# Routing tokens to experts: choice from rows before normalisation, three parts, probabilities by way of memory

## The chip, the core and the metric

The kernel runs on one core of a Trainium2 chip. Five engines of that core work side by side and wait for each other on semaphores: TensorE (PE, matmuls and transposes; PEld is its loading of stationary operands), VectorE (DVE), ScalarE (ACT), GpSimd (POOL) and SyncE (SP). The metric is the device time of one execution, in microseconds (us).

## What is computed

A graph layer and then a mixture of eight experts, on 2048 rows of 512 numbers in fp32:

```python
x = x + gnn(layernorm(x), adj, ...)        # quantised weights, then adj @ support
tokens = layernorm(x)                      # 2048 x 512
logits = tokens @ gate_w                   # 2048 x 8
probs = softmax(logits)
expert_idx = argmax(probs)                 # one expert for each token
mask1 = one_hot(expert_idx, 8)
pos = cumsum(mask1, axis=0) - 1            # the token's place in its expert's list
sec_mask = mask1[:, :, None] * one_hot(pos, 640)
expert_input = einsum('tec,td->ecd', sec_mask, tokens)
h = relu(einsum('ecd,edf->ecf', expert_input, w1))
expert_output = einsum('ecf,efd->ecd', h, w2)
out = x + einsum('tec,ecd->td', probs[:, :, None] * sec_mask, expert_output)
```

## The kernel before

The rows are cut into 16 tiles of 128. Nothing is scheduled by a planner: each engine's instructions stand in the order in which its function writes them, and semaphores tie the engines together.

**Stage A** (up to about 73 us) makes the graph layer's support matrix `S`, and three row tiles of `adj @ S` beside it. **Stage B** (to about 193 us) makes the other thirteen. For a row tile `t`, PE's `tile` runs 10 of 16 column tiles of `adj_rows` (two matmuls each), then `gate_in` (four transposes of the tile before this one), then the other six column tiles, then `gate_out` (the eight logits of the tile before, from what ACT copied out of PSUM in `xn1T_copy`). DVE's `post` follows a tile: x1 (the sum with the input, into `x`, line 728), its statistics, ACT's square root (`sd_rows`), four small operations of `rsqrt`, and the normalised row xn into the ring `xn_ring` (line 741). `gate_in` waits for xn. POOL stores each x1 row in `out` and each xn row in `xn_rows` (`rows_dma`). ACT and DVE also split every 512 columns of the incoming fp32 data into a high and a low part (`split_hi`/`split_lo`, `expert_hi`/`expert_lo`) for PE.

**Routing.** DVE's `choose` turns logits into a one-hot `mask`; PE's `choices` turns masks into places within the experts' lists with small bf16 matmuls against `tri` and `ones_b`; DVE's `assign_slots` turns a place into a column (`col_hot`, `tok_by_col`) and a row (`r_hot`); PE's `tokens` multiplies these, so that a table of token numbers by slot stands in PSUM; DVE makes the indices `slot_idx` of it (lines 863 and 864). This is done for tiles 0 to 11 during tiles 13 to 15, and for tiles 12 to 15 after the last one. In `group_b` on DVE:

```python
                    post(t, row_acc[j % 2], j, g)
                    if last and j == 1:
                        choose(slice(0, EARLY), 1)
                    if last and j == 2:
                        assign_slots(slice(0, EARLY), 1)
```

Behind `slot_idx` DVE writes `prob_by_col` (three operations on 768 columns, lines 867 to 869), from which PE makes the probabilities by slot in 16 matmuls (line 1139), and the table of passes `tab_i` (lines 874 to 901). POOL copies three columns of `slot_idx` to `idx_g` and gathers the first expert's rows with three indirect DMAs (line 346). PE turns them (`rows_turned`, line 1149), ACT and DVE copy them out as high and low parts (`xT_copy`), and the first pass may start.

**Stage C** is a loop of passes, one for each expert of up to 320 tokens (and more if one has more than that; the traced run makes eight). A pass is four chunks of `up` (line 1167) and `down` (line 1178) matmuls. `between` the chunks PE turns back the outputs of the last pass (`final`, line 1157) and turns the rows of the next. DVE's `final` (line 929) adds output times probability `p_s` to the residual rows; POOL scatters them (line 401), then in `residual` picks `p_s` from `slot_p` and gathers the next residual rows (line 392), and in `gather` the rows of the pass after next.

## Time and profile before

| what | value |
|---|---|
| median of 3 runs | 673.39 us (672.86 to 673.5) |
| the profiled execution | 675.87 us, its span (first to last instruction) 674.3 us |
| busy, share of the span | PE 89%, DVE 61%, ACT 44%, POOL 16% |
| chain that ended last | PE 82%, DVE 9%, nothing visible ("issue") 4%, ACT 2%, DMA 1% |
| mean granted TensorE clock | 0.962 of full speed |
| stage A, stage B, routing, stage C | to about 73, to 192.6, to 218.9, to 674.3 us |

The time in this document's rows is counted from the start of the span. An instruction's row tells how long it ran; what ended the idle time ahead of it stands in brackets. The chain of waits is followed backwards from the last instruction, so a row in it is one on which the end depended. The span is 1.6 us shorter than the execution's own time, and that execution was 2.5 us slower than the median.

### The profile page before, as it was taken

How to read it: one execution, taken by the hardware profiler on the slowest of the kernel's cores; microseconds unless marked ns; L12 is line 12 of the kernel's file. 1: busy time of each engine (PE TensorE's matmuls, PEld its weight loads, DVE VectorE, ACT ScalarE, POOL GpSimd, SP SyncE). 2: the span in 40 equal slices, each digit the busy share in tenths (PEclk: the TensorE clock that was granted, in tenths of full speed). 3: DMA queues.
4: the chain of work that ended last, by engine and by line, in shares of the span. 5: the costliest groups of instructions: out<-in, count | busy, mean ns of one | idle time of the engine just before them, and what ended most of it. 6: DMA issues, size and time to landing. Idle time of an engine off the chain costs nothing.

```text
span 674.3 us, 13468 instructions
## 1 busy us (share of the span) xinstructions
PE 603.3 (89%) x4232; PEld 562.4 (83%) x4233; DVE 411.3 (61%) x842; ACT 296.9 (44%) x577; POOL 107.1 (16%) x148
## 2 busy tenths in 40 slices
PE   0699999999974899999999999989999999999991
PEld 0477778888864789999999999879999999989990
DVE  6897685666567445665666666546556666656531
ACT  1688363333220345544554544435454544544420
POOL 1000021111112301001400400400130140140021
PEclk9899989999985889999999999999999999999996
DMA  8504485445111534453553555533473375345110
GB/s 337 224 1 170 160 304 196 182 176 187 64 64 28 185 125 145 183 219 136 198 232 153 193 204 200 185 143 136 163 269 146 144 257 199 141 175 204 54 35 35
DMA packets 20311, 110.44 MB, mean 164 GB/s; under 512 B 4285, under 2 KB 4285, under 8 KB 9408
## 3 DMA queue, kind: packets, MB, share of 16 engines
q1 hardware_dynamic: 12528, 89.15, 34.4%
q0 software_dynamic: 7760, 20.99, 9.0%
q8 instruction: 14, 0.23, 0.2%
q14 instruction: 9, 0.07, 0.0%
HBM read 100.29 MB, written 13.63 MB: 169 GB/s over the span
## 4 chain that ended last, share of the span: by engine, by line
PE 82%; DVE 9%; issue 4%; ACT 2%; DMA 1%; POOL 0%; SPq 0%; DVEq 0%; ACTq 0%; POOLq 0%
PE row_acc L1167 30%; PE y_acc L1178 29%; PE row_acc L1058 12%; PE tp L1157 2%; PE y_acc L1005 2%; PE tp L1149 2%; PE y_acc L1052 2%; DVE bn L643 1%; PE row_acc L995 1%; PE tp L1042 1%; ACT hi L432 1%; DVE lo L591 1%; DMA x<-x_rows 1%; PE row_acc L1139 1%; PE tp L1016 1%
## 5 line engine op out<-in xcount | busy, mean ns | idle before, releaser
L1167 PE MATMUL row_acc<-S,hi 128*128 x1024 | 203.1, 295 | 12.7 <-issue 12.1
L1178 PE MATMUL y_acc<-fr,hi 128*128 128x256 f32 (+3 forms) x1024 | 196.3, 288 | 0.0
L1167 PEld LDWEIGHTS row_acc<-S,hi 128*128 128x128 f32 x1024 | 164.7, 193 | 19.4 <-issue 19.1
L747 DVE TENSOR_TENSOR lo<-raw,hi 128x512 fp32r<-128x512 f32 x256 | 165.5, 688 | 2.7
L1178 PEld LDWEIGHTS y_acc<-fr,hi 128*128 128x128 f32 x1024 | 161.0, 190 | 0.0
L1167 PE MATMUL row_acc<-S,lo 128*128 x512 | 148.8, 291 | 0.0
L1178 PE MATMUL y_acc<-fr,lo 128*128 128x256 f32 (+3 forms) x512 | 147.1, 287 | 0.0
L489 ACT ACTIVATE hi<-raw 128x512 fp32r<-128x512 f32 x256 | 146.3, 623 | 0.0
L965 DVE SCALAR_TENSOR_TENSOR fr<-row_acc,fr 128x320 fp32r<-128x320 f32 x128 | 62.7, 490 | 121.4 <-ACT fr L568 121.4
L568 ACT ACTIVATE fr<-row_acc 128x320 fp32r<-128x320 f32 x128 | 56.1, 438 | 158.5 <-PE row_acc L1167 157.8
L1167 PEld LDWEIGHTS row_acc<-S,lo 128*128 128x128 f32 x512 | 98.9, 193 | 0.0
L1178 PEld LDWEIGHTS y_acc<-fr,lo 128*128 128x128 f32 x512 | 97.2, 190 | 0.0
L1058 PE MATMUL row_acc<-S,hi 128*128 128x512 f32 x208 | 84.8, 408 | 0.0
L1058 PE MATMUL row_acc<-S,lo 128*128 128x512 f32 x208 | 82.4, 396 | 0.0
L401 POOL DMA_INDIRECT out_rows<-fb,idx_s x24 | 23.7, 986 | 287.9 <-DVE fb L929 287.3
L591 DVE SCALAR_TENSOR_TENSOR lo<-raw,con,hi 128x512 fp32r<-128x512 f32 x64 | 44.6, 746 | 7.3 <-ACT hi L432 7.1
L536 ACT ACTIVATE S<-tp 128x512 f32 (+3 forms) x27 | 14.2, 527 | 78.2 <-PE tp L1149 78.2
L1058 PEld LDWEIGHTS row_acc<-S,hi 128*128 128x128 f32 x208 | 39.7, 191 | 7.9
L1058 PEld LDWEIGHTS row_acc<-S,lo 128*128 128x128 f32 x208 | 39.7, 191 | 7.8
L432 ACT ACTIVATE hi<-raw,con 128x512 fp32r<-128x512 f32 x64 | 42.0, 712 | 5.6 <-PE y_acc L1005 5.5
L916 DVE TENSOR_TENSOR S<-tp,S 128x512 f32 (+3 forms) x27 | 16.3, 603 | 34.4 <-ACT S L536 34.4
L929 DVE SCALAR_TENSOR_TENSOR fb<-tp,p_s,fb 128x512 f32<-128x512 f32 (+1 forms) x24 | 17.8, 745 | 19.8 <-PE tp L1157 19.7
(168 smaller groups left out, 501.1 us busy)
## 6 DMA issues: line engine op xcount, KB each, us to landing
raw<-experts SPq DMA_DIRECT2D x64, 1024.0 KB, 5.2
raw<-adj_tiles SPq DMA_DIRECT2D x16, 1024.0 KB, 5.1
x<-x_rows SPq DMA_DIRECT2D x4, 1024.0 KB, 9.9
out_rows<-x POOLq DMA_DIRECT2D x16, 256.0 KB, 2.4
xn_rows<-fb POOLq DMA_DIRECT2D x16, 256.0 KB, 2.3
fb<-gnn_weight SPq DMA_DIRECT2D x1, 1024.0 KB, 6.9
fb<-xn_rows,idx_g POOLq DMA_INDIRECT x27, 3.4
fb<-out_rows,idx_s POOLq DMA_INDIRECT x24, 4.3
```

The costliest lines, as they stand in the source:

```text
L401: nc.gpsimd.indirect_dma_start(out=out[:, :], out_offset=bass.IndirectOffsetOnAxis(ap=idx_s[0:n, c:c + 1], axis=0), in_=xres[0:n, c, :], i ...
L432: nc.scalar.activation(piece(hi, slot, j), piece(raw, slot, j), ACT.Copy if scale is None else ACT.Identity, scale=1.0 if scale is None el ...
L489: nc.scalar.activation(piece(hi, slot, j), piece(raw, item % RING, j), ACT.Copy).then_inc(hi_ready, 1)
L568: nc.scalar.activation(h_hi[:, s % 2, :], row_acc[s % 2][:, 0:HALF], ACT.Relu) \
L591: v.scalar_tensor_tensor(out=piece(lo, slot, j), in0=a, scalar=scale, in1=b, op0=ALU.mult, op1=ALU.subtract).then_inc(lo_ready, 1)
L747: v.tensor_tensor(piece(lo, slot, j), piece(raw, item % RING, j), piece(hi, slot, j).bitcast(F32), ALU.subtract).then_inc(lo_ready, 1)
L916: v.tensor_tensor(x_lo, tp[(c + 1) % 2][:, 0:KD * n].rearrange("p (k n) -> p k n", k=KD), x_hi.bitcast(F32), ALU.subtract).then_inc(xt_lo, 1)
L929: v.scalar_tensor_tensor(out=xres[0:n, c, :], in0=tp[c % 2][0:n, :], scalar=p_s[0:n, c:c + 1], in1=xres[0:n, c, :], op0=ALU.mult, op1=ALU. ...
L965: v.scalar_tensor_tensor(out=h_lo[:, s % 2, :], in0=row_acc[s % 2][:, 0:HALF], scalar=0.0, in1=h_hi[:, s % 2, :].bitcast(F32), op0=ALU.max ...
L1058: last = mm(row_acc[j % 2][:], part[:, j, jt * P:(jt + 1) * P], S[:, jt, :], start=(jt == 0 and part is hi), stop=(jt == NT - 1 and part i ...
L1167: last = mm(row_acc[i % 2][:, 0:w], a[:, 0, at:at + P], b(k, w), start=(k == 0 and m == 0), stop=(k == KD - 1 and m == 2))
L1178: last = mm(y_acc[k][:, 0:w], a[:, 1, at:at + P], b[:, i % 2, 0:w], start=False, stop=False, skip_group_check=True)
```

## The change

It touches routing and what feeds it; the matmuls of the three stages stay as they are.

- x1 goes into a ring (`x1_ring`) and xn into `x`. `gate_in` transposes x1 and waits for x1 alone. So that logits of x1 rank the experts as those of xn do, the gate's columns are centred at the start (four more matmuls, one DVE operation); the scale 1/sd is kept for every token (`rs_all`, one more DVE copy a tile) and applied ahead of the exponentials.
- The parts of routing are now tiles 0 to 11, 12 to 14, and 15. `choose` and `assign_slots` of the first stand ahead of `post` of tile 13, those of the second ahead of `post` of tile 15. PE's `choices` and `tokens` are put between the column tiles of 13 and 15; `gate_out` of tile 14 too.
- The last tile has functions of its own, `choose_last` and `assign_last`, with fewer and smaller operations, and `slot_idx` is one operation.
- POOL gathers the first expert's rows straight by `slot_idx`.
- The 16 probability matmuls and their three DVE operations are gone. PE transposes the probabilities once behind `rows_turned`, DVE copies them out, POOL stores them in `prob_rows`, and `residual` gathers them: three more indirect DMAs of 4 bytes a token in each pass. PE's loads from `tab_i` now stand ahead of the first `rows_turned`.

```diff
             def post(t, acc, j, g):
 
                 dve.wait_ge(acc_full, NT + t + 1)
-                xt = x1_row(t)
-                v.scalar_tensor_tensor(out=xt, in0=acc[:], scalar=k_out, in1=xt, op0=ALU.mult,
+                if t is not HEAD:
+                    dve.wait_ge(tp_full, NT + t - RING + 1)
+                    wait_apart(dve, x1_out[j], 16 * g, vec_tick)
+                x1 = x1_ring[:, j, :]
+                v.scalar_tensor_tensor(out=x1, in0=acc[:], scalar=k_out, in1=x_row(t), op0=ALU.mult,
                                        op1=ALU.add).then_inc(x1_ready, 1)
...
+                v.tensor_scalar(x_row(t), x1, mv[:, 0, 0:1], rs[:, 0, 0:1], ALU.subtract, ALU.mult) \
                     .then_inc(xn1_ready, 1)
+                ch.done(v.tensor_copy(rs_all[:, bass.ds(t, 1)], rs[:, 0, 0:1]))
...
+                    if last and j == 1:
+                        choose(PARTS[0], 1)
+                        assign_slots(PARTS[0], 1)
+                    if last and j == 3:
+                        choose(PARTS[1], 2)
+                        assign_slots(PARTS[1], 2)
                     post(t, row_acc[j % 2], j, g)
-                    if last and j == 1:
-                        choose(slice(0, EARLY), 1)
-                    if last and j == 2:
-                        assign_slots(slice(0, EARLY), 1)
...
+            def assign_last(t):
+
+                dve.wait_ge(pos_ready, len(PARTS))
+                dve.wait_ge(mask_ready, len(PARTS))
+                at = pos[:, t:t + 1]
+                ends, steps, inside = (seg_tmp[:, i, :] for i in range(3))
+                ch.then(v.tensor_tensor(inside_e[:], prefix_last, mask[:, t, :], ALU.mult))
+                ch.then(v.tensor_reduce(at, inside_e[:], AX, ALU.add))
...
+            def last_tile(t, j):
+
+                adj_rows(t, j, range(2), False)
+                gate_in(t, (j - 1) % 2, (j - 1) % RING)
+                adj_rows(t, j, range(2, 6), False)
+                gate_out(t)
+                adj_rows(t, j, range(6, 10), False)
+                choices(PARTS[1], 2)
+                tokens(PARTS[0], 1)
+                adj_rows(t, j, range(10, NT), True)
...
-            pool.wait_ge(rows_out, 16 * NT)
-            for j in range(RING):
-                pool.wait_ge(xn_out[j], 16 * (NT // RING))
+            pool.wait_ge(xn_out, 16 * NT)
             pool.wait_ge(idx_ready, 1)
-            nc.gpsimd.tensor_copy(idx_g[:], slot_idx[:, 0:NSEG]).then_inc(staged, 1)
-            pool.wait_ge(staged, 1)
             for c, n in enumerate(SLOT_TILES):
-                gather_dma(c, n)
+                gather_dma(c, n, slot_idx)
...
+                for c, n in enumerate(SLOT_TILES):
+                    nc.gpsimd.indirect_dma_start(
+                        out=p_s[0:n, c:c + 1], out_offset=None, in_=prob_rows[:, :],
+                        in_offset=bass.IndirectOffsetOnAxis(ap=idx_s[0:n, c:c + 1], axis=0),
+                        bounds_check=T - 1, oob_is_err=False).then_inc(x1_in[c], 16)
...
-            choices(slice(EARLY, NT), 2)
+            choices_last(NT - 1)
...
-            tokens(slice(EARLY, NT), 2)
-            pe.wait_ge(prob_ready, 1)
-            for t in range(NT):
-                last = mm(prob_ps, r_hot[:, t, :], prob_by_col[:, t, :, :].rearrange("p j c -> p (j c)"),
-                          start=(t == 0), stop=(t == NT - 1))
-            last.then_inc(prob_done, 1)
+            tokens(PARTS[2], 3)
```

How the order of instructions moves is shown at three places. On DVE, the end of the first `assign_slots` (lines 817 to 822, now 876 to 881) and the `post` that stands behind it. Before:

```order
L817 TENSOR_TENSOR fb<-iota_r,small 128x576 [waits vec_chain]
L820 TENSOR_TENSOR fr<-fb,tok 128x576 [waits vec_chain]
L822 TENSOR_TENSOR fr<-iota_r,small 128x1536
L728 SCALAR_TENSOR_TENSOR x<-row_acc,con,x 128x512 [waits acc_full]
L731 BN_STATS bn<-x 128x6 [waits x1_ready]
```

And in the changed kernel:

```order
L876 TENSOR_TENSOR fb<-iota_r,small 128x576 [waits vec_chain]
L879 TENSOR_TENSOR fr<-fb,tok 128x576 [waits vec_chain]
L881 TENSOR_TENSOR fr<-iota_r,small 128x1536
L752 SCALAR_TENSOR_TENSOR fb<-row_acc,con,x 128x512 [waits x1_out1,acc_full,tp_full]
L755 BN_STATS bn<-fb 128x6 [waits x1_ready]
```

Before, the `post` behind it is that of tile 15; now it is that of tile 13 (the ring's slot 1, `x1_out1`).

On PE, what stands between the last column tile of stage B and the turning of the gathered rows (`y_acc<-gate` are logits, `y_acc<-fr` is `tokens`, `mask,tri` and `mask,ones_b` are `choices` and counts, `row_acc<-S,fr` the probabilities). Before:

```order
L1118 MATMUL y_acc<-fr 128x48 x11
L1042 MATMUL tp<-ident,fb 128x128 [waits xn1_ready]
L1042 MATMUL tp<-ident,fb 128x128 x3
L1052 MATMUL y_acc<-gate,fb 128x8 [waits xn1T_ready]
L1052 MATMUL y_acc<-gate,fb 128x8 x3
L1105 MATMUL y_acc<-mask,tri 128x32 [waits mask_ready]
L1109 MATMUL y_acc<-mask,ones_b 128x32 x12
...
L1118 MATMUL y_acc<-fr 128x48 [waits r_hot_ready,tok_ready]
L1118 MATMUL y_acc<-fr 128x48 x3
L1139 MATMUL row_acc<-S,fr 128x96 [waits prob_ready]
L1139 MATMUL row_acc<-S,fr 128x96 x15
```

And in the changed kernel:

```order
L1196 MATMUL row_acc<-mask,ones_b 128x8 x15
L1102 MATMUL tp<-ident,fb 128x128 [waits x1_ready]
L1102 MATMUL tp<-ident,fb 128x128 x3
L1208 MATMUL y_acc<-fr 128x48 [waits r_hot_ready,tok_ready]
L1208 MATMUL y_acc<-fr 128x48 x2
L1112 MATMUL y_acc<-gate,fb 128x8 [waits xn1T_ready]
L1112 MATMUL y_acc<-gate,fb 128x8 x3
L1201 MATMUL row_acc<-mask,tri 128x8 [waits mask_ready]
L1227 MATMUL row_acc<-mask,ones_b 128x8 x16
L1208 MATMUL y_acc<-fr 128x48 [waits r_hot_ready,tok_ready]
L1318 TENSOR_LOAD tab_i [waits tab_ready]
L1319 TENSOR_LOAD tab_i
```

The transposes wait for x1 in place of xn, one matmul of `choices` and one of `tokens` are left behind the last mask, the probabilities are gone, and the two loads from `tab_i` stand ahead of the turning.

On POOL, the first gather. Before:

```order
L369 COPY idx_g<-slot_idx 128x3 [waits xn_out2,xn_out3,xn_out1,idx_ready,xn_out0,rows_out]
L346 DMA fb<-xn_rows,idx_g 128x512 [waits staged]
L346 DMA fb<-xn_rows,idx_g 128x512
L346 DMA fb<-xn_rows,idx_g 64x512
L374 TENSOR_LOAD tab_i [waits tab_ready]
```

And in the changed kernel:

```order
L363 DMA fb<-xn_rows,slot_idx 128x512 [waits idx_ready,xn_out]
L363 DMA fb<-xn_rows,slot_idx 128x512
L363 DMA fb<-xn_rows,slot_idx 64x512
L387 TENSOR_LOAD tab_i [waits tab_ready]
L387 ISA x2
```

The copy and its wait are gone, and the gather waits for the indices and the stored xn rows itself.

## Rows read from the trace of the kernel before

**Rows 1.** Chain of waits, stage B's end to first pass: start us, us, what.

```profile
192.94 0.67 DVE x L728
...
198.53 1.89 PE y_acc L1052 x8
...
207.07 0.21 DVE slot_idx L864
...
210.18 3.65 PE row_acc L1139 x16
...
218.87 5.16 PE row_acc L1167 x24
```

**Rows 2.** Chain of waits, tile 13 of stage B.

```profile
167.15 4.70 PE row_acc L1058 x20
171.84 0.44 PE tp L1042 x4
...
175.04 0.79 PE y_acc L1052 x8
```

**Rows 3.** Timeline of DVE: start us, us, engine, line, operation, operands, count.

```profile
183.78 0.75 DVE L728 SCALAR_TENSOR_TENSOR x<-row_acc,con,x 128x512 f32<-128x512 f32 x1 [1.13 <-PE row_acc L1058]
...
187.52 0.25 DVE L800 TENSOR_TENSOR key<-y_acc,mask 128x96 f32<-128x96 f32 x1
...
210.04 0.16 DVE L874 COPY cnt<-y_acc 128x8 f32<-128x8 f32 x1
...
213.87 0.20 DVE L901 CAST tab_i<-tab 128x64 int32<-128x64 f32 x1
```

**Rows 4.** Timeline of PE.

```profile
184.42 0.46 PE L1109 MATMUL y_acc<-mask,ones_b 128*128 128x88 bf16 x11
...
193.38 1.50 PE L1118 MATMUL y_acc<-fr 128*128 128x48 f32 x12
...
213.63 1.95 PE L1149 MATMUL tp<-ident,fb 128*128 128x128 f32 x8
```

**Rows 5.** Timeline of ACT: four pieces of expert data, a square root, a copy of transposes.

```profile
177.23 2.18 ACT L489 ACTIVATE hi<-raw 128x512 fp32r<-128x512 f32 x4
...
185.73 0.29 ACT L483 ACTIVATE sd<-mv,con 128x1 f32<-128x1 f32 x1 [4.13 <-DVE mv L733]
...
197.88 0.60 ACT L477 ACTIVATE fb<-tp 128x512 f32<-128x512 f32 x1 [2.79 <-PE tp L1042]
```

**Rows 6.** Stretch: us, busy us of PE, PEld, DVE, ACT, POOL, granted clock, DMA share, GB/s.

```profile
192.60:196.70 4.10, 2.28 (x21) 2.17 (x19) 3.06 (x9) 0.29 (x1) 0.54 (x1) 0.94 0.17 64
```

**Rows 7.** Timeline of POOL: last store of xn, first gather, a later copy.

```profile
197.33 0.54 POOL L358 DMA_DIRECT2D xn_rows<-fb  x1 [2.40 <-DVE fb L741]
207.45 0.73 POOL L369 COPY idx_g<-slot_idx 128x3 int32<-128x3 int32 x1 [9.58 <-DVE slot_idx L864]
209.10 1.09 POOL L346 DMA_INDIRECT fb<-xn_rows,idx_g  x1 [0.92 <-POOL idx_g L369]
...
217.16 0.18 POOL L380 COPY idx_g<-slot_idx 128x3 int32 x1 [4.38 <-PE tp L1149]
```

**Rows 8.** Page part 6, DMA issues: count, KB each, median us to landing.

```profile
xn_rows<-fb POOLq DMA_DIRECT2D x16, 256.0 KB, 2.3
...
fb<-xn_rows,idx_g POOLq DMA_INDIRECT x27, 3.4
```

**Rows 9.** Timeline of POOL: a gather of rows in a pass, the last residual gather.

```profile
382.12 1.02 POOL L346 DMA_INDIRECT fb<-xn_rows,idx_g  x1 [0.89 <-POOL idx_g L380]
...
652.12 0.95 POOL L392 DMA_INDIRECT fb<-out_rows,idx_s  x1 [0.30 <-issue]
```

**Rows 10.** Timeline of PE: first entry to `between`; `rows_turned` in a later pass.

```profile
236.99 0.94 PE L1157 MATMUL tp<-ident,fb 128*128 128x128 f32 x4 [4.12 <-issue]
...
395.40 0.60 PE L1149 MATMUL tp<-ident,fb 128*128 128x128 f32 x4
```

**Rows 11.** Timeline of DVE, the last three `final`.

```profile
658.45 2.24 DVE L929 SCALAR_TENSOR_TENSOR fb<-tp,p_s,fb 128x512 f32<-128x512 f32 x3 [0.98 <-PE tp L1157]
```

More of the change, by code:

```diff
@@ L211, in gnn_moe_kernel @@
         gate_done = sem("gate_done")
-        rows_out = sem("rows_out")
-        xn_out = [sem(f"xn_out{s}") for s in range(RING)]
+        x1_out = [sem(f"x1_out{s}") for s in range(RING)]
+        xn_out = sem("xn_out")
+        gate_mean = sem("gate_mean")
+        gate_centred = sem("gate_centred")
+        prob_out = sem("prob_out")
         shift_ready = sem("shift_ready")
@@ L338, in _ @@
             ch.done(nc.gpsimd.tensor_copy(tok1[:], rev_i[:]))
+            for i, at in enumerate(SEG_LO):
+                end = (SEG_LO + [CAP])[i + 1]
+                ch.done(nc.gpsimd.memset(seg_lo[:, i:i + 1], float(at)))
+                ch.done(nc.gpsimd.memset(seg_hi[:, i:i + 1], float(end)))
+                ch.done(nc.gpsimd.memset(seg_len[:, i:i + 1], float(at - SEG_LO[i - 1] if i else 0)))
+            ch.done(nc.gpsimd.memset(p_s[:], 0.0))
             ch.wait()
@@ L407, in _ @@
             pool.wait_ge(prob_set, 1)
+            pool.dma_start(prob_rows.rearrange("(t p) a -> t (p a)", t=NT), probT[:]).then_inc(prob_out, 16)
+            for j in range(RING):
+                pool.wait_ge(x1_out[j], 16 * (NT // RING))
+            pool.wait_ge(prob_out, 16)
             residual(0)
@@ L610, in _ @@
             dve.sem_inc(yt_vec, 2)
-            for c in range(NSEG):
+            for c in range(2):
                 dve.sem_inc(fin_ready[c], FIN_0[c])
@@ L853, in _ @@
             group_b(3, True)
[L856 to L870 removed]
+            choose_last(NT - 1)
+            assign_last(NT - 1)
+            dve.wait_ge(tok_done, 1)
+            v.tensor_scalar(slot_idx[:], tok_ps, -1.0, 2.0 * T, ALU.mult, ALU.add).then_inc(idx_ready, 1)
+            ch.then(v.tensor_scalar(lgs[:, NT - 1, :], late_logits[:, NT - 1, :], mx[:, NT - 1:NT], None, ALU.subtract))
+            v.tensor_tensor(lgs[:], lgs[:], spread(rs_all, slice(0, NT), E), ALU.mult).then_inc(shift_ready, 1)
             ov, incl, tmp = cnt[:, 1, :], cnt[:, 2, :], cnt[:, 3, :]
@@ L987, in _ @@
                 mm(stat_ps[:, i:i + 1], mean_w[:], src, start=True, stop=True).then_inc(stat_mm, 1)
+            pe.wait_ge(small_in, 32)
+            for k in range(KD):
+                last = mm(gate_ps, mean_w[:], gate[:, k, :], start=(k == 0), stop=(k == KD - 1))
+            last.then_inc(gate_mean, 1)
             pe.wait_ge(need_ready, 1)
@@ L1038, in gate_in @@
             def gate_in(step, b, slot):
-                pe.wait_ge(xn1_ready, step)
+                pe.wait_ge(x1_ready, step)
                 for k in range(KD):
-                    last = nc.tensor.transpose(tp[b][:, k * P:(k + 1) * P], xn_ring[:, slot, k * P:(k + 1) * P],
+                    last = nc.tensor.transpose(tp[b][:, k * P:(k + 1) * P], x1_ring[:, slot, k * P:(k + 1) * P],
                                                ident[:])
@@ L1048, in gate_out @@
                 pe.wait_ge(xn1T_ready, step)
-                late = isinstance(step, int) and step > EARLY
+                late = isinstance(step, int) and step > PARTS[0].stop
                 dst = (late_cols if late else logit_cols)[:, bass.ds(step, 1), :].rearrange("p a e -> p (a e)")
@@ L1111, in choices, with choices_before_last, choices_last @@
                 last.then_inc(pos_ready, 1)
+            def choices_before_last(t):
+                for sh in range(1, t + 1):
+                    mm(prefix_last, ones_b[:], mflat[:, (t - sh) * E:(t - sh + 1) * E], start=(sh == 1), stop=False)
+            def choices_last(t):
+                pe.wait_ge(mask_ready, len(PARTS))
+                mm(prefix_last, tri[:], mflat[:, t * E:(t + 1) * E], start=False, stop=True).then_inc(pos_ready, 1)
             def tokens(ts, part):
@@ L1228, in between @@
                     pe.nop()
+            tokens_next = pe.alloc_register("tokens_next")
+            pe.wait_ge(tab_ready, 1)
+            pe.reg_load(tokens_next, tab_i[0:1, 2, 0:1])
+            n_pass = pe.value_load(tab_i[0:1, 3, 0:1], min_val=E, max_val=E + MAX_OVER)
             for c in range(NSEG):
```

143 lines of the change are left out of this document (87 added, 56 removed).

## The prediction

> **What bounds the kernel now.** The table of time and profile says that PE is busy for 89% of the span and carries 82% of the chain of waits. I therefore read the chain first, in order of time, and looked for the stretch in which it leaves PE. There is one long one: PE ends stage B at 192.6 us (the chain's logits of tile 14 take their place there, and DVE's x1 of tile 15 stands at 192.94), and the first `up` matmul starts at 218.87 [rows 1]. In these 26.3 us the chain goes through nearly every step of routing. Next come the timelines of that stretch, engine by engine, for what each step costs and where each engine stands when another one calls for it, and then the tiles ahead of it, since the change moves work into them. The adjacency tiles are PE's alone: 20 matmuls in 4.70 us, four transposes 0.44, twelve matmuls, logits 0.79 [rows 2], one tile every 8.69 us, with nothing waited for. DVE waits some 1 to 4 us a tile (1.13 ahead of tile 14's x1 [rows 3]). What is taken from the 26.3 us comes off the end; what is put into the tiles on PE goes on it, one for one.
>
> **Part 1: what moves into tiles 13 to 15.** I number times as in the trace of before. Tile 13 starts at 167.15 on PE. Its 18 matmuls (4.24, from 4.70 for 20), transposes (0.44) and eight matmuls (1.84) bring PE to 173.7, where `choices` of tiles 0 to 11 now stands. Its mask needs five small operations of DVE behind tile 12's `post` and one expert piece, an estimate of 172.4, so it is not waited for. The choices cost 0.5 us [rows 4]; they cost that before too, a tile later, so this is a shift and no cost. DVE, however, then does `assign_slots` ahead of tile 13's `post`: from 187.52 to the next x1 at 192.94 it took 5.4 us [rows 1, 3]. So x1 of tile 13, which followed the end of its tile at 175.0 [rows 2], comes at 174.2 + 5.4 = 179.6, and DVE leaves this `post` 3.9 us later (3.74 from x1 to the next operation [rows 3], and 0.16 for the copy into `rs_all`), at 183.5.
> PE asks for that x1 at row 10 of tile 14, at 181.05: covered by 0.7 us. But ACT's square root of tile 13 waits for it, 1.95 us behind x1's start, and takes 0.29 [rows 3, 5]; the four expert pieces follow (2.18), then the copy of tile 13's transposes (0.60) [rows 5]: done at 184.5. PE has ended tile 14 at 184.25 and stalls 0.3 for it. DVE's four pieces take 2.5, so x1 of tile 14 ends at 186.75. PE asks for it after only two column tiles of tile 15, at 186.3: a stall of 0.45. Beyond these, tile 15 now holds three things that stood behind it: logits of tile 14 (0.79 [rows 2]), choices of tiles 12 to 14 (0.5), tokens of tiles 0 to 11 (1.4 of the 1.50 [rows 4], the rest overlaps). DVE's `choose` and `assign_slots` of that part, some 4.3 of the 6.9 us that part two took from its logits to its index (200.4 to 207.3 [rows 1]), stand beside PE's work and end at 195.6. Sum: 0.3 + 0.45 + 0.79 + 0.5 + 1.4, and 0.4 for the restarts between them: **PE leaves tile 15 at 196.4, 3.8 us later than at 192.6**.
>
> **Part 2: from there to the index.** x1 starts at 196.65 (0.21 behind PE as for tile 14, and 0.05 for the added semaphore waits). The transposes no longer wait for statistics and normalisation, 3.1 us in the old chain. They are not what ends last, though: in ACT's order the square root stands ahead of the copy, so the copy runs from 198.9 to 199.5 (1.95 + 0.29 behind x1, then 0.60 [rows 5]). The logits then take 0.79 at full clock or 1.89 as in the old chain [rows 1, 2]. Which one is the first unknown. Before, PE had been idle since 194.9 and the stretch to 196.7 shows a granted clock of 0.94 [rows 6], so it stood at 2.4 GHz for most of it and fell to 1.2 some 1.3 us into the idle time. Now PE has 15 small matmuls, the transposes and three of `tokens` in between and is idle for about 1.0 us ahead of the logits; I take 0.79, and keep 1.1 us more as the other end. DVE leaves `post` at 200.55, about when the logits come. The steps behind it took 6.9 us. The new ones I take at the pace of the table's small operations, some 22 in 4.03 us, 0.2 each [rows 3]: `choose_last` has four (0.85), the last `choices` is one matmul (0.35 with the hand-overs) in place of 16, `assign_last` runs eight, three of them not waited for (1.4), `tokens` has one matmul (0.6 with the hand-overs), the index one operation (0.21 [rows 1]). Sum from 200.6: 3.4. **The index is there at 204.0; before at 207.28** [rows 1].
>
> **Part 3: from the index to the first pass.** POOL took 0.17 + 0.73 for the copy and 0.92 more to the gather, at 209.10 [rows 7]. Now only 0.15 + 0.92: the gather starts at 205.1. The xn rows must be stored first: the last xn ends 3.8 us behind x1, at 200.4, its store starts 0.66 later as at 197.33 [rows 7] and lands 2.3 us on [rows 8], at 203.4. Covered by 0.6 us; were it to take 3.4 like a gather, it would cost 0.5. The first gather lands 3.4 us on [rows 8], at 208.5. PE is not free to turn it: the loads from `tab_i` now stand ahead, and they wait for DVE's table. DVE starts it 0.5 behind the index (the two operations on `lgs`) and needs 4.03 us from 210.04 to the end of line 901 [rows 3]: 208.6. Two loads and their checks I put at 1.0, the value between 0.6 and 1.6, as no row of mine shows them on the path. So the turning starts at 209.6. From its start at 213.63 [rows 4] to the first matmul at 218.87 [rows 1] it was 5.24 us; the turning of the second and third pieces, ACT's and DVE's copies and the loop's start are unchanged, and the new transpose of the probabilities fits behind DVE's second copy. The 3.65 us of probability matmuls and three DVE operations ahead of them are gone [rows 1], which is why the table and no longer they come last. **The first pass starts at 214.9, before at 218.87: 4.0 us earlier.** With the slow logits it is 2.9.
>
> **Part 4: edits at nothing.** The gate's mean and centring fall into DVE's and PE's idle time at 15 and at 70 us. In each of the eight passes POOL issues three more gathers, each some 1.3 us (1.02 and 0.30 between issues), less a copy: 3.7 us. A pass's first gather of rows at 382.12 [rows 9] lands at 385.5 and is turned at 395.40 [rows 10]: a cover of 9.9 us, 6.2 after. At the end the cover is thinner: the third residual gather starts at 652.12 [rows 9], so those of the probabilities would start up to 655.9 and land by 659.3; the third `final` starts at 659.9 (658.45 + 2.24 less 0.75 [rows 11]). Cover 0.6 us. Storing the probabilities is behind the first pass.
> The sum: 674.3 - 4.0 of span. That execution took 675.87, 2.5 more than the median; I take the difference off the median: 673.39 - 4.0 = **669.4 us**.
>
> **A rule of the skill against this.** The first copy of the index took 0.73 us where the same copy took 0.18 at 217.16 [rows 7]; DVE ran three large operations with two inputs in SBUF beside the first and none beside the second. The Trainium skill, SBUF — State Buffer, SBUF: two separate sides, says that DVE and GpSimd share a pair of ports under an exclusive lock, and that DVE copies and scalar operations in fast modes keep GpSimd from writing DMA descriptors. By that rule the trace agrees on the copy. By the same rule the earlier gathers, which now start inside DVE's table, would be held, and the sum would be 1 to 3.5 us less than it is.
>
> **Rivals.**
> (a) *The gathers wait for DVE's table.* They would be issued when it ends, 4.6 us behind the index in place of 1.1: 3.5 us later, and turned at 212.0 in place of 209.6. Gain 1.6: 671.8. Against: before, the first of the three was issued at 209.10 and the others behind it, under the same table that starts at 210.04 [rows 3, 7], and it took 1.09 against 1.02 in a pass [rows 9]. Chance 0.05. The rule above is the one that would make it so.
> (b) *A new wait in tiles 13 to 15, or the cold logits.* Covers of 0.7 and 0.6 us are small, and tile 15's stalls may be twice what I have. Gain 1.4 to 2.8: about 671.3. Chance 0.17.
> (c) *Slower.* At its first entry to `between` PE stands idle for 4.12 us with nothing shown that it waits for [rows 10]. I read it as a jump to code that has to be fetched. The changed kernel's code lies elsewhere, and its loads and branches ahead of the loop are in another order. One more such idle time in routing, where nothing covers it, costs 4.1 and leaves no change (673.5); two make it 677.6, slower. It decides from the second on, or from one of more than 5.4 us. For it: one was seen. Against: only three instructions more on PE. Chance of no change 0.05, of slower 0.05.
> (d) *The probabilities come late at the end.* From a cover of 0.6 us on each further us counts in full; if each of the three small gathers took 2.3 us to issue, it would cost 2.4 and give 671.8. Chance 0.04.
> (e) *More than forecast.* The idle time of 4.12 us goes away, or ACT's copy comes ahead of its place in my order: 665.3 to 668.4. Chance 0.07.
> (f) *It does not shorten the chain*, since the table of passes alone sets the first pass. The table follows the last mask, which also moves; no change. Chance 0.02.
>
> **How the numbers follow.** The forecast, 668.4 to 670.3, has 0.55. With (b), (a) and (d) up to 671.8 it is 0.81, and the parts of (e) above 667.7 make up for what lies beyond. So the range is 667.7 to 671.9. A measurement can tell 0.2%, 1.35 us, from no change: faster is below 672.0, slower above 674.7. Faster: 0.55 + 0.17 + 0.05 + 0.04 + 0.07, less 0.03 for their edges, 0.85; same 0.05 + 0.02 + 0.02, with the edges 0.09; slower 0.06.
>
> **What would show it.** In the profile after: x1 of tile 13 near 179.6; idle times of PE of some 0.3 and 0.45 around tile 15; its end near 196.4; logits of tile 15 in 0.8 and not 1.9 us; the index 7.6 us behind the end of tile 15; the first gather 1.1 behind the index and beside DVE's table, at about 1.1 us each; PE's loads ended by DVE's table and not the gather's landing; the first `up` near 214.9; the passes unchanged to 1 us; DVE's last three `final` waiting for PE. The prediction is wrong if PE's end of tile 15 is past 198, if the gathers are stretched, or if an idle time with no releaser stands elsewhere than before.

## The result, and the profile after

| | device us, median | range | runs | profiled execution |
|---|---|---|---|---|
| before | 673.64 | 672.86 to 677.66 | 14 | 675.87, span 674.3 |
| changed | 672.26 | 669.96 to 673.31 | 14 | 669.96, span 668.3 |

The ratio is 0.9969 with a 95% interval of 0.9956 to 0.9981: faster by 0.3%, some 2 us. I had forecast 669.4 and a range of 667.7 to 671.9, so the sign was right and the time was outside the range: about half of the 4.0 us came. The profile after is of a run 2.3 us under its median, the profile before of one 2.2 us over its own, so their spans lie 6.0 us apart. Whoever reads these two profiles alone sees a gain that the medians do not have. So first what the trace says of the mechanism, then where the rest is.

The page after, parts 1 and 2 (busy time with its share and instructions; granted clock in 40 slices, in tenths):

```profile
PE 599.4 (90%) x4240; PEld 558.0 (83%) x4241; DVE 411.4 (62%) x867; ACT 296.6 (44%) x577; POOL 133.1 (20%) x183
...
PEclk9999999999995999999999999989999999999996
```

The chain of waits after, in order of time: start us, us, what. It answers to [rows 1, 2]:

```profile
165.24 4.24 PE row_acc L1118 x18
...
182.31 0.03 issue
182.34 1.06 PE y_acc L1112 x8
...
194.36 0.76 DVE fb L752
...
196.61 0.49 ACT fb L498
...
197.15 1.79 PE y_acc L1112 x8
...
202.22 0.22 DVE slot_idx L920
...
203.41 3.56 DMA fb<-xn_rows,slot_idx
206.97 0.93 issue
207.89 1.12 PE tp L1235 x4
...
212.06 1.09 issue
213.15 2.93 PE row_acc L1253 x12
```

Tile 13 starts at 165.24, 1.91 us sooner than in the trace before; 1.6 of this is a stretch at half clock in stage B that only the trace before has. The distances, not the times, are to be compared. From tile 13 to the first `up` matmul it is 47.91 us, before 51.72 [rows 1, 2], and I had said 47.75. In the chain the probability matmuls are gone, the copy on ACT waits for the square root and not for the normalised rows, and the gather follows the index directly. POOL, then DVE, at that place (start us, us, engine, line, operation, operands, idle before and what ended it), in answer to [rows 7] and [rows 3]:

```profile
203.41 1.09 POOL L363 DMA_INDIRECT fb<-xn_rows,slot_idx  x1 [4.06 <-DVE slot_idx L920]
204.81 1.03 POOL L363 DMA_INDIRECT fb<-xn_rows,slot_idx  x1 [0.30 <-issue]
206.14 0.96 POOL L363 DMA_INDIRECT fb<-xn_rows,slot_idx  x1 [0.30 <-issue]
```
```profile
177.48 0.75 DVE L752 SCALAR_TENSOR_TENSOR fb<-row_acc,con,x 128x512 f32<-128x512 f32 x1
...
194.36 0.75 DVE L752 SCALAR_TENSOR_TENSOR fb<-row_acc,con,x 128x512 f32<-128x512 f32 x1 [1.27 <-PE row_acc L1118]
...
202.22 0.21 DVE L920 TENSOR_SCALAR slot_idx<-y_acc 128x48 int32<-128x48 f32 x1 [0.50 <-PE y_acc L1208]
...
206.50 0.19 DVE L954 CAST tab_i<-tab 128x64 int32<-128x64 f32 x1
```

The three gathers are issued in 1.09, 1.03 and 0.96 us while DVE works on its table, which ends at 206.69. They are not held: the rule that the prediction names against itself, and rival (a) with it, asked for a wait until the table's end, and in this trace the measurement decides against it.

### The profile page after: what moved, and what is told of

Its sections match the earlier page's. It is cut to its first block, busy times and chain, and to the rows that moved or that the text cites. A ratio compares the mean times of both kernels' runs of the same rounds, so it can differ in the third digit from the quotient of the medians.

```text
span 668.3 us, 13573 instructions
## 1 busy us (share of the span) xinstructions
PE 599.4 (90%) x4240; PEld 558.0 (83%) x4241; DVE 411.4 (62%) x867; ACT 296.6 (44%) x577; POOL 133.1 (20%) x183
## 4 chain that ended last, share of the span: by engine, by line
PE 83%; DVE 7%; issue 4%; ACT 2%; DMA 1%; POOL 0%; SPq 0%; DVEq 0%; ACTq 0%; POOLq 0%
PE row_acc L1253 31%; PE y_acc L1264 29%; PE row_acc L1118 12%; PE y_acc L1065 2%; PE y_acc L1112 2%; PE tp L1243 2%; PE tp L1235 2%; ACT hi L453 1%; DVE bn L664 1%; PE row_acc L1055 1%; PE tp L1102 1%; DMA x<-x_rows 1%; DVE lo L612 1%; DMA fb<-xn_rows,slot_idx 1%; PE tp L1076 1%
## 5 line engine op out<-in xcount | busy, mean ns | idle before, releaser
L372 POOL DMA_DIRECT2D out_rows<-fb x16 | 8.8, 553 | 124.7 <-DVE fb L752 66.3
```

## The experiments

Below, "handover" is the time from the end of tile 15 to the first `up` matmul, "stage C" what follows to the end of the span, and "stage B" what lies between the first adjacency matmul and the end of tile 15. A stretch at half clock is one whose granted clock is 0.50, that is 1.2 GHz of 2.4; those quoted in the expectations are 3.4 us long or twice that. A kernel whose name begins with a_ is built on the changed one, with b_ on the one before. All ratios are to runs of the kernel before on the same chip.

**Copies.** Both kernels once more, unchanged, and the changed one a third time.

> The kernel before once more, unchanged, to see how its times and its granted clock scatter and whether its ordinary execution holds the stretch at the lower clock that its trace had at 97 to 100 us. Theory S (stage B luck: the trace of before held a dip of 1.9 us that most of its runs don't have, the trace of after none): this trace has no dip there, the time is 673.0 to 673.6 and the clock 0.965 or above. Theory P (the passes or the handover differ from run to run): the dip is there again and the difference lies elsewhere. Ratio to the kernel before: 1.000 by both.

> The changed kernel once more, unchanged. Its first trace was of one of its fastest executions (669.96, median 672.26). Theory S: the handover from tile 13's start (165.24) to the first up matmul (213.15) takes 47.9 us again, and a slower execution shows its 2 us as a stretch at half clock in stage A or B, near the idle time of 1.2 us at 93.5 or that of 0.6 at 84. Theory P: stage A and B as before, and the 2 us stand behind 213 in the passes. Ratio 0.997.

> The changed kernel once more, unchanged, as the base of the other runs of this row and for another trace. Theory of the half-clock stretches: the span is a fixed part plus 1.7 us for every stretch of 3.4 us at half clock in which PE works; handover 18.2 to 19.0 us; a median of 672.4; the runs lie in steps of some 1.7 us, the mean clock going with them. Rival (waits that differ from run to run): spans that differ at the same mean clock by more than 1 us.

| kernel | median | ratio (95%) | stage B | handover | stage C |
|---|---|---|---|---|---|
| before | | | 119.06 | 26.13 | 455.43 |
| b_again | 675.02 | 1.0018 (0.9998 to 1.0037) | 119.06 | 26.11 | 455.26 |
| changed | 672.26 | 0.9969 (0.9956 to 0.9981) | 120.74 | 18.98 | 455.15 |
| a_again | 672.45 | 0.9984 (0.9968 to 1.0001) | 122.33 | 18.22 | 455.09 |
| a_third | 671.69 | 0.9960 (0.9944 to 0.9976) | 120.71 | 18.60 | 459.07 |

Stage B takes 1.6 us more when a stretch at half clock falls near 97 us (both traces of the kernel before and a_again have it, the other two not), as the same stretch of the changed kernel and of a_again shows (columns: us, busy us of PE, PEld, DVE, ACT, POOL, granted clock, DMA share, GB/s):

```profile
96.00:100.00 4.00, 4.00 (x19) 3.27 (x18) 3.20 (x11) 2.11 (x5) 0.54 (x1) 1.00 1.03 389
```
```profile
96.00:100.00 4.00, 4.00 (x12) 3.19 (x12) 3.21 (x11) 1.79 (x4) 0.54 (x1) 0.58 1.00 388
```

At equal clock the change puts 3.3 us into stage B and takes 7.1 to 7.9 from the handover: 3.9 to 4.6 us net, 4.2 on average, in the three copies. But stage C of one and the same kernel takes 455.1 us or 459.1. Pooled, 38 runs of the changed kernel have a mean of 672.0 (standard error 0.2) and 151 of the one before 674.3 (0.1): 2.3 us. So 4.2 come at the first pass, and 1.9 of them do not reach the end.

This 1.9 is a subtraction, of a mean of runs from a distance read in traces. The traces themselves show 1.1 of it: stage C takes 455.4 and 455.3 us in the two of the kernel before, 456.4 on average in the three of the changed one, and the two executions of the kernel before lie 1.6 and 1.3 us over its mean. Stages A and B leave little room for the rest: stage B starts at 73.2 to 74.3 us in the traces of either, and the stretch near 97 us is in three of the six traces of kernels built on the one before and in five of the fourteen built on the changed one.

Where stage C varies is seen in the timeline of PE. The changed kernel, then a_third, at the first entry to `between` in pass one and in pass five:

```profile
231.12 0.83 PE L1243 MATMUL tp<-ident,fb 128*128 128x128 f32 x4 [3.98 <-issue]
233.16 0.79 PE L1253 MATMUL row_acc<-S,hi 128*128 x2 [0.35 <-issue]
...
444.49 0.63 PE L1243 MATMUL tp<-ident,fb 128*128 128x128 f32 x4 [2.40 <-issue]
```
```profile
230.79 0.63 PE L1243 MATMUL tp<-ident,fb 128*128 128x128 f32 x4 [3.94 <-issue]
232.84 0.79 PE L1253 MATMUL row_acc<-S,hi 128*128 x2 [0.79 <-issue]
...
447.36 1.09 PE L1243 MATMUL tp<-ident,fb 128*128 128x128 f32 x4 [3.80 <-issue]
```

And in the stretches behind these two places (the same columns), the changed kernel and a_third:

```profile
234.00:238.00 4.00, 4.00 (x32) 4.00 (x32) 2.52 (x5) 2.38 (x6) 0.00 (x0) 0.90 0.00 0
...
450.00:454.00 4.00, 4.00 (x33) 4.00 (x32) 3.45 (x6) 2.81 (x6) 0.00 (x0) 1.00 0.09 16
```
```profile
234.00:238.00 4.00, 4.00 (x21) 4.00 (x20) 1.70 (x3) 1.47 (x3) 0.00 (x0) 0.50 0.00 0
...
450.00:454.00 4.00, 4.00 (x21) 4.00 (x20) 1.46 (x3) 1.36 (x4) 1.03 (x1) 0.58 0.17 66
```

Over all traces PE falls idle for 1.7 to 4.7 us at each of the two places, for nothing that the profile names, and the clock is at half behind it for 3.4 us in some traces and 6.8 in others (in one not at all, in the fifth pass): 21 matmuls in 4 us in place of 32. From one pass's first `down` to the next one's, the passes 2, 3, 4, 6 and 7 agree within 0.2 us in the 20 traces of this study, while the first takes 57.1 to 59.4 and the fifth 57.7 to 61.8. The first falls into two groups, by its half-clock stretch: 57.1 to 57.8 us in the eight traces with 3.4 us of it, 58.8 to 59.4 in the twelve with 6.8. In the fifth the idle time varies too, from 1.7 to 3.8. Most of stage C's variation sits in these two; the rest is ahead of the first `down`, 4.4 to 5.5 us where nothing holds the clock and 3.1 in two of the traces below where something does. So neither theory of a_third, stretches alone or waits alone, holds: both vary.

**The small gathers.** The three gathers of probabilities per pass are left out (the experts' part of the output with them).

```diff
-                for c, n in enumerate(SLOT_TILES):
-                    nc.gpsimd.indirect_dma_start(
-                        out=p_s[0:n, c:c + 1], out_offset=None, in_=prob_rows[:, :],
...
-                dve.wait_ge(x1_in[c], 32 * done)
+                dve.wait_ge(x1_in[c], 16 * done)
```

> The changed kernel without the three gathers of probabilities in each pass (p_s stays zero, so the output leaves out the experts' part); all else as changed. Theory P, the passes are slowed by them: faster than the changed kernel by 1 to 2 us. Theory S, they are hidden: within 0.3 us of it.

671.63, ratio 0.9967 (0.9952 to 0.9981): their mean is 0.3 us under the changed kernel's, with an error of 0.4. They are hidden, and they are not where the 1.9 us went. In the changed kernel's trace DVE's last `final` operations wait for PE, 1.03 us, and the last small gather is issued at 649.85, 2.65 us ahead:

```profile
652.50 2.24 DVE L981 SCALAR_TENSOR_TENSOR fb<-tp,p_s,fb 128x512 f32<-128x512 f32 x3 [1.03 <-PE tp L1243]
```

**PE's loads behind the turning**, where they stood before.

```diff
-            pe.wait_ge(tab_ready, 1)
-            pe.reg_load(tokens_next, tab_i[0:1, 2, 0:1])
-            n_pass = pe.value_load(tab_i[0:1, 3, 0:1], min_val=E, max_val=E + MAX_OVER)
             for c in range(NSEG):
...
                 rows_turned(c)
+            pe.wait_ge(tab_ready, 1)
+            pe.reg_load(tokens_next, tab_i[0:1, 2, 0:1])
+            n_pass = pe.value_load(tab_i[0:1, 3, 0:1], min_val=E, max_val=E + MAX_OVER)
```

> The changed kernel with PE's two loads from tab_i behind the turning of the gathered rows, where they stood before. In the trace of after, the first gather lands at 206.97 and PE starts to turn at 207.89, 0.93 later, which I read as the loads. If they are on the path the turning starts at 207.0 and the first up 0.5 to 0.9 us earlier, at 212.3 to 212.7; if the landing of the second and third gather ends last, 0 to 0.3.

671.36, ratio 0.9968 (0.9952 to 0.9985). The handover is 17.38, against 18.22 in a_again, whose last logits also ran at full clock: the 0.93 us of "issue" behind the gather's landing were on the path. Of the 0.8 us the mean shows 0.35, with an error of 0.4.

**Parts alone.** In a_last_normalised the last tile's logits come from the normalised rows again. b_probs_gathered is the kernel before with the probabilities' part only: its transposition, store and small gathers in, the 16 matmuls and DVE's three large operations out.

```diff
-                pe.wait_ge(x1_ready, step)
+                pe.wait_ge(xn1_ready if at_end else x1_ready, step)
```
```diff
-            ch.then(v.tensor_tensor(prob_by_col[:, :, 0, :], col_hot, spread(prob, slice(0, NT), COLS), ALU.mult))
-            ch.then(v.tensor_tensor(col_hot, col_hot, spread(prob, slice(0, NT), COLS), ALU.mult))
...
-                last = mm(prob_ps, r_hot[:, t, :], prob_by_col[:, t, :, :].rearrange("p j c -> p (j c)"),
-                          start=(t == 0), stop=(t == NT - 1))
...
+            nc.tensor.transpose(prob_ps, prob, ident[:]).then_inc(prob_done, 1)
```

> One part of the change undone, for the last tile alone: its logits come from the normalised rows again, so PE's last transposes wait for the normalisation (3.8 us behind x1's start) and not for x1. The handover (end of tile 15 to the first up matmul) grows by 2.1 to 2.3 us, from 18.2-19.0 to 20.5-21.2, if the statistics and the normalisation are on the path as I had it; the median goes from 672.3 to 674.4. Rival: the handover grows by less than 1, because ACT's copy in its order stands behind other work anyway; 673.

> The kernel before with one part of the change alone: the probabilities are transposed, stored and gathered for each pass, and the 16 matmuls and the three large operations of DVE for them are gone. The index stays at 207.3. The first gather's copy takes 0.18 and not 0.73 us if DVE's large operations beside it were what held it, so the gather starts near 208.5, lands near 212.0, DVE's table is there at 211.4, and the first up matmul starts at 217.2: 1.6 us earlier than before, a median of 672.5 against 674.1. Rival: the nine small gathers more per pass cost the passes more than 1 us, and nothing is gained: 674. If the copy stays at 0.73, first up at 217.7.

a_last_normalised: 675.0, ratio 1.0008 (0.9991 to 1.0026), handover 21.83 and so 2.85 more than in the changed kernel's trace (both with the last logits at half clock); the normalised rows end 3.69 behind x1's start. The statistics and the normalisation were on the path, as the first theory has it, by 0.55 to 0.75 us more than it asked for; by the mean, 674.9 against 672.0, this part alone is worth the whole measured gain. b_probs_gathered did what neither theory said: the first pass came only 0.9 us sooner (handover 25.25) and the kernel became slower, 676.05, ratio 1.0028 (1.0008 to 1.0047). POOL in its trace, in answer to [rows 7]:

```profile
205.78 0.22 POOL L369 COPY idx_g<-slot_idx 128x3 int32<-128x3 int32 x1 [9.52 <-DVE slot_idx L870]
207.31 1.10 POOL L346 DMA_INDIRECT fb<-xn_rows,idx_g  x1 [1.31 <-issue]
```

With DVE's three large operations away, the copy beside them takes 0.22 and not 0.73 us. The Trainium skill, SBUF — State Buffer, SBUF: two separate sides, has DVE and GpSimd share a pair of ports under a lock; this pair of traces agrees with it for the copy. The gather behind it then waited 0.4 us longer for "issue", so most of this 0.5 us was not won. The small gathers (three more a pass, not the nine of the expectation) did not slow the passes: 2, 3, 4, 6 and 7 take in this trace what they take without them, to 0.1 us. The loss of 1.7 us against the kernel before, with a first pass that starts 0.9 sooner, is in stage C: 457.49 in this trace, with an idle time of 3.23 us in the fifth pass, and a mean clock of 0.961 over its runs against 0.965.

**Holding the clock.** Matmuls that nobody reads, in PE's idle times of the handover. (a_late_filled has the loads behind the turning besides.)

```diff
+            def keep_clock(n):
+                for _ in range(n):
+                    mm(y_acc[1][:, 0:P], ident[:], iota_r[:], start=True, stop=True)
...
             tokens(PARTS[1], 2)
+            keep_clock(8)
             gate_out(NT)
+            keep_clock(8)
             choices_last(NT - 1)
...
+            keep_clock(10)
             tokens(PARTS[2], 3)
+            keep_clock(38)
```

> The changed kernel with 64 matmuls of 128 columns that nobody reads put into PE's idle time of routing: 8 ahead of the last logits, 8 ahead of the last choices, 10 ahead of the last tokens, 38 behind them. Without them PE's granted clock is at half from about 197 us to 217.5, and the first pass's first 4.4 us run at half clock. Theory 1 (half clock is what costs, and PE's own idle time brings it): logits 0.8 in place of 1.8 us, the turning of eight blocks 1.0 in place of 1.96, the first up matmuls at full clock (2.2 us less in the first pass), together 3 to 4 us: a median near 668.7 against 672.3 of the changed kernel. Theory 2 (the missing gain of the change does not lie in the clock but in waits): the clock may rise, but what is gained is under 1 us, 671.5. Rival 3: low clock given back in routing is taken later, with longer stretches at 230 and 446 us; 672, and the mean clock of the span unchanged at 0.966.

> The same 64 matmuls, and PE's two loads from the table of passes behind the turning of the rows, as they stood before. PE can then turn the first piece as soon as the gather has landed, 0.9 us earlier. Theory 1: 0.5 to 0.9 us less than with the matmuls alone, about 668.0. Theory 2: 670.8, the 0.8 us of the moved loads alone. Rival 3: 671.5.

675.05, ratio 1.0006 (0.9989 to 1.0022), and 674.4, ratio 1.0001 (0.9982 to 1.0020). No theory had these: the clock was held, but the added work stood on the path. PE in a_late_filled:

```profile
203.03 8.73 PE L1216 MATMUL y_acc<-iota_r,ident 128*128 128x128 f32 x76
211.60 1.04 PE L1242 MATMUL tp<-ident,fb 128*128 128x128 f32 x8
```

One call is two instructions of 0.115 us, twice what I had sized by, and the 38 calls ran 4 us past the gather. With the clock at full from the first `up` on, stage C took 453.41, the shortest of all. So 4, 4, 4 and 21 calls, three more ahead of the third turning, and the loads behind it, run twice:

> The loads behind the turning, and unread matmuls of 128 columns sized to the idle times, now that one is known to take 0.23 us: 4 ahead of the last logits, 4 ahead of the last choices, 4 ahead of the last tokens, 21 behind them, 3 ahead of the third turning. Theory: the index stays 7.0 to 7.5 us behind the end of tile 15, the turning starts with the gather's landing, the first up matmul is 15.8 to 16.5 us behind tile 15 (17.4 with the loads alone), and the first pass starts at full clock, which is 2.3 us off stage C: 668.0 against 671.6 of the moved loads alone and 672.3 of the changed kernel. Rival: power given back: the mean clock rises but the stretches at half clock behind 230 and 446 us double, and the median is at 671.

> The version with the loads behind the turning and 36 unread matmuls once more: 669.0 to 669.5, 2.5 to 3 us under the changed kernel and 5 under the one before. Rival: its six runs so far were a lucky draw, and it is at 671, as the moved loads alone.

669.38, ratio 0.9925 (0.9903 to 0.9947), and 666.93, ratio 0.9915 (0.9886 to 0.9944), six runs each, together a mean of 668.5: **3.5 us under the changed kernel and 5.8 under the one before**. PE in the second, up to the third turning, and its clock:

```profile
201.08 4.93 PE L1216 MATMUL y_acc<-iota_r,ident 128*128 128x128 f32 x42
206.00 0.66 PE L1242 MATMUL tp<-ident,fb 128*128 128x128 f32 x4
...
210.78 0.73 PE L1260 MATMUL row_acc<-S,hi 128*128 x2 [1.27 <-issue]
```
```profile
198.00:202.00 4.00, 3.72 (x43) 3.34 (x44) 3.12 (x17) 0.31 (x2) 0.54 (x1) 1.00 0.17 66
202.00:206.00 4.00, 4.00 (x36) 3.82 (x36) 3.31 (x23) 0.28 (x1) 2.93 (x3) 1.00 0.37 92
206.00:210.00 4.00, 2.65 (x20) 1.97 (x19) 2.46 (x6) 1.58 (x3) 0.33 (x2) 1.00 0.08 27
210.00:214.00 4.00, 3.21 (x15) 3.22 (x16) 0.00 (x0) 0.31 (x1) 3.25 (x4) 0.61 0.39 105
```

The handovers are 16.84 and 16.71, 0.6 less than with the loads alone. The other 2.5 us of the gain over that kernel (its mean was 671.6) lie behind the first pass's start, which was at half clock for 4.5 to 5.4 us in the three copies of the changed kernel and here for 3.4 or not at all. The wanted effect of the clock is shown; in one of the two traces the first stretch still fell to half, so there is more to be had.

**When the first pass starts.** To see whether stage C takes a later start one for one, DVE does small copies, one behind the other, ahead of its last copy before the first pass.

```diff
                 dve.wait_ge(xt_hi, NSEG * p + c + 1)
+                if isinstance(p, int) and c == 2:
+                    for _ in range(8):
+                        ch.then(v.tensor_copy(tmp, incl))
```

(4, 8 or 14 copies; 7 in the last kernel, which also has the loads behind the turning.)

> The changed kernel with eight small copies of DVE, one behind the other (1.6 us), ahead of its last copy before the first pass: nothing else is late for it, so the first up matmul comes some 1.5 us later. Theory 1 (times add up): +1.5, a median of 673.9. Theory 2 (the first pass starts inside a stretch at half clock whose end does not move with it, so a later start runs less of its work at half clock): +0.2 to +0.9, 672.6 to 673.2, with stage C (first up matmul to the end) shorter than in the changed kernel by 0.7 or more.

> The same eight copies in the kernel before, at the same place: the first up matmul 1.5 us later than at 218.8. Theory 1: 674.2 + 1.5 = 675.7. Theory 2: +0.2 to +0.9 as well, 674.4 to 675.1; if the two kernels start the first pass at different points of such a stretch, the two medians move by different amounts.

> The kernel before with 14 small copies of DVE in place of 8 ahead of its last copy before the first pass: the first up matmul 3.4 us later than in the kernel before (1.94 for 8 copies), which is as long as one stretch at half clock. Theory of place (what stage C takes depends on where its start and its idle times lie against the stretches at half clock, and a shift by one stretch puts them back): +3.4, a median of 677.6, below the 679.1 of the run with the shorter delay. Theory of sums (a later start costs its own length and the 4.5 us of the shorter delay were 1.9 and something that the copies bring): +6.0, 680.2.

> The same 14 copies in the changed kernel, 3.4 us. Theory of place: +3.4 on its 672.0, 675.4. Theory of sums, from the +1.4 of 8 copies: +2.5 to 3.4. The two theories differ little here; it is the counterpart of the run before it, and its difference to that one is what the change is worth at equal place: by the theory of place the same 2 us as without delays.

> The kernel before with 4 copies, 0.95 us. Theory of place: more than its length, +1.5 to +3 (676 to 677), since 0.9 us less and 1.9 us more both came out above the kernel before. Theory of sums: +0.95, 675.2.

> The changed kernel with 4 copies of DVE ahead of its last copy before the first pass, 0.85 us of delay as the same 4 copies gave in the kernel before. The first up matmul is then some 3.35 us earlier than in the kernel before, measured from the front of stage B, in place of 4.2. Theory of place: stage C costs there what it costs in the kernel before (and with it delayed by 3.24: both had no extra), so a mean of 674.25 - 3.35 = 670.9, 1.1 us under the changed kernel without the delay (mean 671.97 of 38 runs). Theory of sums: 671.97 + 0.85 = 672.8.

> The loads behind the turning (0.8 us earlier) and 7 copies (1.65 us later): the same place as the run before it, 3.35 us ahead of the kernel before. Theory of place: a mean of 670.9, under the moved loads alone (671.6). Theory of sums: 671.6 + 1.65 = 673.3.

The delay is read from PE's idle time ahead of the first `up` (1.42 us in the changed kernel, 1.98 in the one before). The kernel before, then b_up_later:

```profile
218.87 0.79 PE L1167 MATMUL row_acc<-S,hi 128*128 x2 [1.98 <-issue]
```
```profile
218.94 0.79 PE L1170 MATMUL row_acc<-S,hi 128*128 x2 [3.91 <-issue]
```

"Place" is how much sooner or later the first pass starts than in the kernel before, at equal clock in stage B; "left over" is the change of the mean less the place.

| kernel | median | ratio (95%) | place | mean, against 674.3 | left over |
|---|---|---|---|---|---|
| a_loads_late | 671.36 | 0.9968 | -5.0 | -2.7 | +2.3 |
| changed, 38 runs | | | -4.2 | -2.3 | +1.9 |
| a_late_up_2us | 672.39 | 0.9965 (0.9951 to 0.9979) | -3.5 | -2.2 | +1.3 |
| a_up_1us | 670.87 | 0.9948 (0.9932 to 0.9964) | -3.35 | -3.1 | +0.3 |
| a_up_later | 673.10 | 0.9989 (0.9970 to 1.0009) | -2.3 | -0.7 | +1.6 |
| a_up_3us | 675.48 | 1.0020 (1.0003 to 1.0037) | -1.0 | +1.1 | +2.1 |
| b_probs_gathered | 676.05 | 1.0028 | -0.9 | +1.7 | +2.6 |
| b_up_1us | 674.34 | 1.0011 (0.9992 to 1.0031) | +0.85 | +0.5 | -0.3 |
| b_up_later | 679.12 | 1.0076 (1.0054 to 1.0099) | +1.9 | +4.8 | +2.9 |
| b_up_3us | 677.19 | 1.0057 (1.0034 to 1.0080) | +3.2 | +3.0 | -0.2 |

The standard error of a mean is 0.4 to 0.6. The same 1.9 us of delay cost 4.8 in one kernel, more than either theory had, and 1.6 in the other. In the kernel before, 3.2 us of delay came out 1.8 us faster than 1.9 us of delay (error 0.8). In the two traces it is the clock: behind both idle times b_up_later is at half for 6.8 us and b_up_3us for 3.4, and stage C takes 458.4 and 453.9. The same stretches of b_up_later, then of b_up_3us:

```profile
241.00:245.00 4.00, 4.00 (x21) 4.00 (x20) 1.78 (x3) 1.59 (x4) 0.00 (x0) 0.50 0.00 0
456.00:460.00 4.00, 4.00 (x19) 4.00 (x18) 1.74 (x3) 1.47 (x3) 0.00 (x0) 0.50 0.17 66
```
```profile
241.00:245.00 4.00, 4.00 (x36) 4.00 (x35) 2.85 (x7) 2.92 (x6) 0.00 (x0) 1.00 0.00 0
456.00:460.00 4.00, 4.00 (x33) 4.00 (x32) 3.47 (x6) 2.39 (x5) 0.00 (x0) 1.00 0.24 53
```

And the changed kernel, delayed by 0.85 us, had a mean of 671.2 against 672.0, where sums ask for 672.8. The theory of place was made from the first two delayed runs. Of the five behind them three came where it said (b_up_3us, a_up_3us, a_up_1us) and two did not: b_up_1us cost 0.5 and not 1.5 to 3, and a_late_up_2us came out between the two theories (672.1, with 670.9 and 673.3 expected). So I take as shown that a start of stage C does not carry through to the end one for one. That the changed kernel stands at a place with about 2 us left over, and the one before at a place with little, is how the table reads, on a scale whose zero is the kernel before itself; what sets the amount at a place stays open. One rival is not tested: the copies also move DVE's instructions behind them, and no run has them where they delay nothing.

## Why the prediction was wrong

The mechanism was right up to the first pass, and its size there too. The failing step is the last one, **"The sum: 674.3 - 4.0 of span", with "the passes unchanged to 1 us"**: I took stage C as a constant behind a start that moves. It is not: first and fifth pass vary from 116.4 to 120.7 us together, with the length of two idle times and of the half-clock stretches behind them, and by the subtraction above the changed kernel loses 1.9 us there on average. That stage C agrees to 0.3 us in the first two traces (455.4 and 455.2) was luck; a_third has 459.0. That I had only one trace of a time that scatters by 4 us hid it; the two half-clock stretches behind 237 and 452 us could have been seen in it, and I read the clock at one place only [rows 6]. To the kernel before I gave 673.39, the median of three runs, where 151 have a mean of 674.3; that was an error of 0.9 towards too low a forecast. These two terms make up the 2.9 us between 669.4 and 672.26, and it took both to leave the range: with either alone the time would have been 670.3 or 671.3. Why the half-clock stretches and the idle times are longer in one execution than in another stays open.

Point by point:

- **Part 1**: stage B 3.3 us longer at equal clock, 3.8 forecast. The stalls of 0.3 and 0.45 us were not there as idle time: ACT's copy ends at 182.28 and PE stands for 0.03 (the eight logits behind it took 1.06 and not 0.79, so most of the first was paid there), and x1 of tile 14 ends at 184.29, 0.14 ahead of PE's call. x1 of tile 13 starts 12.24 behind the tile's start, 12.45 forecast.
- **Part 2**: the index comes 8.26 us behind tile 15 in the changed kernel's trace and 7.53 in a_again, 7.6 forecast. The difference is the clock, which I had at full: the logits took 1.79 us in the one and 1.06 in the other. Which one comes differs between copies, so neither value was the right one to choose alone.
- **Part 3**: the gather starts 0.98 behind the index (1.1), is issued in 1.09 (1.1) and its landing, at 206.97, comes 0.28 behind DVE's table, where I had the table 0.1 behind the landing. This tie did not matter; that the loads took 0.93 (1.0) behind either did, and moving them gave 0.8. The first `up` is 47.91 behind tile 13 (47.75).
- **Part 4**: the small gathers are hidden, also at the end.
- **Rivals**: (a), gathers held by DVE's table, is refuted by the three issue times. (b) came as to its cold logits (0.7 us, in one copy of three at the full size, 0.4 in another), not as to its waits. (c), a new idle time in routing, did not come; one of its kind stands in the fifth pass of both kernels, 2.02 to 3.80 us in their copies, and I had not seen it. (d) did not come. Of (e), the idle time of 4.12 us stayed, at 3.98. (f) is refuted.

## What to carry to other kernels

Before a gain at one place is taken off the whole time, ask whether the rest is a constant: run copies of the kernel, put the spread of the traces stage by stage beside each other, and expect a few us to vary where PE restarts after idle times. An idle PE costs twice, its wait and the half clock behind it; matmuls that nobody reads, sized to the idle time by a duration from the trace, were worth more here than the change itself (3.1 us by the means over the kernel with the loads moved, against 2.3), and sized twice too long they took all of it back.

## What was unexpected of the hardware

- Stretches at half clock near 97 us, behind an idle time of some 1.2 us at 93.5, come in some executions of a kernel and not in others, and cost 1.6 us.
- The idle time in the fifth pass is 1.66 to 3.80 us over all traces, and at the first entry to `between` 3.68 to 4.70, with no releaser in the profile. That code has to be fetched there is my reading; no run tests it.
- An indirect gather of 4 bytes a row takes as long to issue as one of 2 KB a row: POOL in the changed kernel's last residuals.

```profile
645.99 0.94 POOL L404 DMA_INDIRECT fb<-out_rows,idx_s  x1 [0.30 <-issue]
647.24 1.00 POOL L409 DMA_INDIRECT p_s<-prob_rows,idx_s  x1 [0.30 <-issue]
```
